# Graph convolution and attention on one core: which tiles stay plain float32, by layer, and where the row sums lie

### What is the reference?

```python
def _normalize_adj(adj):
    deg = jnp.sum(adj, axis=-1)
    dinv = jnp.power(deg + EPS, -0.5)
    return dinv[:, :, None] * adj * dinv[:, None, :]
def _gcn(x, adj_norm, W, b, act):
    z = jnp.einsum('bij,bjf->bif', adj_norm, x)
    z = jnp.einsum('bif,fo->bio', z, W) + b
    return act(z) if act is not None else z
h = _gcn(x, adj_norm, W1, b1, jax.nn.relu) + x
h = _gcn(h, adj_norm, W2, b2, jax.nn.relu) + h
h = _gcn(h, adj_norm, W3, b3, None) + h
# then, per graph: scores of all node pairs, masked by adj > 0, softmax, times adj, times h,
# relu, and a gate that mixes the result with x
```

### What does the change do?

The set of plain tiles becomes a set for each layer: 2, 6, 10 and 14 in the first as before, only 6 and 14 in the second and third, so tiles 2 and 10 are split there. The counts that waits refer to follow from it. Of the 32 row sums of the next graph 14 are issued in the second layer and 18 in the third; by the rule of before it was 17 and 15.

```diff
-NATIVE = (2, 6, 10, 14)
-SPLIT_TILES = [t for t in range(T) if t not in NATIVE]
-SPLIT_UNIT = [t not in NATIVE for _, t, _ in UNITS]
+NATIVE = ((2, 6, 10, 14), (6, 14), (6, 14))
+SPLIT_TILES = [(layer, t) for layer in range(L) for t in range(T) if t not in NATIVE[layer]]
+SPLIT_UNIT = [t not in NATIVE[layer] for layer, t, _ in UNITS]
...
-SUM_SPANS = ((1, 2, 32), (2, 4, 29))
-SUM_AT = [u for layer, first, end in SUM_SPANS for u in range(layer * UL + first, layer * UL + end)]
-SUMMED_BY = {u: DEG_UNITS * (i + 1) // len(SUM_AT) for i, u in enumerate(SUM_AT)}
+SUM_SPANS = ((1, 2, 32, 0, 14), (2, 2, 31, 14, DEG_UNITS))
+SUMMED_BY = {layer * UL + u: done + (upto - done) * (u - first + 1) // (end - first)
+             for layer, first, end, done, upto in SUM_SPANS for u in range(first, end)}
...
-    return layer * len(SPLIT_TILES) + sum(1 for s in SPLIT_TILES if s <= t)
+    return sum(1 for s in SPLIT_TILES if s <= (layer, t))
...
-            xs = xs_full if t in NATIVE else xs_hi
+            xs = xs_full if t in NATIVE[layer] else xs_hi
...
-            if t in NATIVE:
+            if t in NATIVE[layer]:
                 return
...
-            if h == 0 and t in NATIVE:
+            if h == 0 and t in NATIVE[layer]:
                 pe.wait_ge(s_xhi, L * T * b + layer * T + t + 1)
             elif h == 0:
-                pe.wait_ge(s_xlo, L * len(SPLIT_TILES) * b + split_tiles(layer, t))
+                pe.wait_ge(s_xlo, len(SPLIT_TILES) * b + split_tiles(layer, t))
...
-            if t in NATIVE:
+            if t in NATIVE[layer]:
```

More of the change, by code:

```diff
@@ L997, in pool_layers @@
                     pool.wait_ge(s_xhi, L * T * b + (L - 1) * T + (g + 1) * TG)
-                    pool.wait_ge(s_xlo, L * len(SPLIT_TILES) * b + split_tiles(L - 1, (g + 1) * TG - 1))
+                    pool.wait_ge(s_xlo, len(SPLIT_TILES) * b + split_tiles(L - 1, (g + 1) * TG - 1))
                     h = feat[:, g * TG:(g + 1) * TG]
```

### Where does the old version spend its time?

One profiled execution on the slowest core, in us unless ns is written; L12 is line 12 of the kernel. 1 busy time (PEld: TensorE's weight loads), 2 busy tenths in 40 slices (PEclk: granted clock), 3 DMA queues, 4 the chain that ended last, 5 costly groups with the idle time before them and its releaser, 6 DMA issues.

```text
span 2335.2 us, 26268 instructions
## 1 busy us (share of the span) xinstructions
PE 2209.4 (95%) x8422; PEld 1477.8 (63%) x8422; DVE 1838.2 (79%) x2755; ACT 1580.6 (68%) x2414; POOL 603.7 (26%) x231
## 2 busy tenths in 40 slices
PE   5799999999999999999999999999999999999997
PEld 2367665776666765766657766576666776567754
DVE  3578789877797788987889867988779778898754
ACT  0278675877758777686776867678675877655474
POOL 2101271013600155001630126201370015500164
PEclk9899999999999999999999999999999999999999
DMA  9725385533754358452774537554385534830001
GB/s 199 144 73 171 86 177 132 179 129 99 170 143 164 127 127 173 125 171 103 159 161 141 167 91 165 139 168 146 91 179 126 180 122 121 174 88 1 25 23 42
DMA packets 382296, 303.83 MB, mean 130 GB/s; under 512 B 25680, under 2 KB 349392, under 8 KB 382160
## 3 DMA queue, kind: packets, MB, share of 16 engines
q1 hardware_dynamic: 364880, 294.29, 48.1%
q10 hardware_dynamic: 17280, 7.87, 1.5%
HBM read 276.89 MB, written 25.17 MB: 129 GB/s over the span
## 4 chain that ended last, share of the span: by engine, by line
PE 79%; DVE 12%; SPq 3%; issue 2%; ACT 1%; POOL 1%; DMA 1%; DVEq 0%; POOLq 0%; ACTq 0%
PE ps_z L977 17%; PE ps_z L865 12%; PE ps_z L872 10%; PE ps_z L874 10%; PE ps_z L876 10%; PE ps_e L961 4%; PE ps_e L963 4%; PE ps_e L965 4%; DVE a_lo L671 4%; PE ps_e L887 3%; SPq L374 3%; DVE adj_t L615 2%; DVE prob L799 2%; PE ps_z L936 1%; PE ps_e L935 1%
## 5 line engine op out<-in xcount | busy, mean ns | idle before, releaser
L671 DVE TENSOR_TENSOR a_lo<-adj_t,a_hi 128x1024 fp32r<-128x1024 f32 x576 | 696.2, 1233 | 93.9 <-ACT a_hi L477 92.1
L477 ACT ACTIVATE a_hi<-adj_t 128x1024 fp32r<-128x1024 f32 x512 | 533.1, 1052 | 196.7 <-PE ps_z L876 195.9
L1011 POOL TENSOR_TENSOR prob<-prob,adj_t 128x2048 f32<-128x2048 f32 (+1 forms) x128 | 479.0, 3742 | 260.7 <-ACT prob L587 260.7
L977 PE MATMUL ps_z<-prob,h_norm 128*128 128x512 f32 x1024 | 459.6, 593 | 11.6 <-issue 10.4
L872 PE MATMUL ps_z<-a_hi,xs_lo 128*128 128x512 f32 x1152 | 422.7, 448 | 48.7 <-DVE a_lo L671 30.3
L874 PE MATMUL ps_z<-a_hi,xs_hi 128*128 128x512 f32 x1152 | 359.1, 393 | 0.0
L876 PE MATMUL ps_z<-a_lo,xs_hi 128*128 128x512 f32 x1152 | 355.8, 390 | 0.0
L865 PE MATMUL ps_z<-adj_t,xs_full 128*128 128x512 f32 x768 | 354.0, 592 | 0.0
L1000 POOL TENSOR_TENSOR feat<-feat,bias 128x512 f32<-128x512 f32 x32 | 59.7, 1866 | 1048.3 <-DVE xs_lo L656 1022.4
L977 PEld LDWEIGHTS ps_z<-prob,h_norm 128*128 128x128 f32 x1024 | 193.1, 190 | 215.4 <-issue 206.0
L872 PEld LDWEIGHTS ps_z<-a_hi,xs_lo 128*128 128x128 f32 x1152 | 207.1, 189 | 159.9 <-issue 124.8
(11 more groups left out here) (85 smaller groups left out, 2197.3 us busy)
## 6 DMA issues: line engine op xcount, KB each, us to landing
deg_rows<-in_adj_dram SPq DMA_DIRECT2D x224, 512.0 KB, 4.5
stage<-in_adj_dram SPq DMA_DIRECT2D x896, 128.0 KB, 3.2
first<-in_adj_dram SPq DMA_DIRECT2D x64, 256.0 KB, 7.5
feat<-in_x_dram SPq DMA_DIRECT2D x64, 128.0 KB, 3.6
x_dram<-feat SPq DMA_DIRECT2D x32, 256.0 KB, 2.3
h_dram<-h_rows SPq DMA_DIRECT2D x40, 192.0 KB, 2.1
h_in<-h_dram ACTq DMA_DIRECT2D x120, 64.0 KB, 3.2
x_back<-x_dram SPq DMA_DIRECT2D x40, 192.0 KB, 2.9
```

The lines of the kernel that those rows point to most:

```text
L477: nc.scalar.activation(a_hi[BUFFER[u]][:], half_columns(t, h), ACT.Copy).then_inc(s_hi_act, 1)
L671: nc.vector.tensor_tensor(a_lo[BUFFER[u]][:], half_columns(t, h), a_hi[BUFFER[u]][:].bitcast(F32), ALU.subtract).then_inc(s_lo, 1)
L977: last = nc.tensor.matmul(ps_z[g], h_norm[t % 2][:], natural(prob[t % RINGC][:], g), start=t == 0, stop=t == T - 1)
L1011: nc.gpsimd.tensor_tensor(r, r, adj_t[:, t, cols], ALU.mult).then_inc(s_prob, 1)
```

### How fast was the old version?

| what | before |
|---|---|
| median of 3 executions | 2336.68 us (2336.63 to 2339.92) |
| profiled execution, its time and its span | 2337.07 us, span 2335.2 us |
| TensorE (matmul) busy | 2209.4 us (95%) |
| VectorE busy | 1838.2 us (79%) |
| ScalarE busy | 1580.6 us (68%) |
| GpSimd busy | 603.7 us (26%) |
| chain that ended last | TensorE 79%, VectorE 12%, the rest under 4% each |
| TensorE waits for `a_lo` of VectorE | 30.3 us in 30 waits |

### Did it help?

Change in run time: +0.51%.

The changed kernel takes 2350.2 us (median of six executions, 2349.39 to 2351.95) against 2338.3 us before on the same chip: 11.9 us more, a ratio of 1.0051 (95% interval 1.0040 to 1.0062).

What follows compares the result with a forecast made beforehand. TensorE was taken to bound the second and third layers; tile 2 losing 0.8 us and tile 10 gaining 0.7, with hand-over, add 0.1 to 0.2 us a layer, some 3 us over 16 layers: 2340 us, between 2331 and 2348.

Steps and rivals of the forecast that it cites:

- TensorE set the pace: Second and third layers: TensorE bounds them, busy 50.33 us of a 51.60 us stretch, VectorE 43.41 and ScalarE 43.12.
- tile 10 would gain: Late in the second and third layers, where VectorE idles: splitting tile 10 saves its full 0.70 us a layer.
- tile 2 would lose: Behind the epilogues: two more `a_lo` make TensorE wait 1.5 us against 0.70 saved, so each layer loses 0.8 us.
- this hand-over: Passing work between engines, included in the net 0.1 to 0.2 us more in each second and third layer.
- some 3 us over 16 layers: Second and third layers of eight graphs: tile 2's loss and tile 10's gain net 0.1 to 0.2 us more each.
- The named way to a slower kernel: Third layer: ScalarE rises to about 50 us and loses its lead; 1 us lost in seven graphs gives 2347 us.

### Why was the prediction wrong?

The main cause of the 11.9 us: splitting tile 2 in the second and third layer lengthens them, because TensorE then waits for VectorE, which there still works off the epilogues of the layer before. Alone it made the kernel 23.5 us slower (2361.48 us). Splitting tile 10 made it 14.7 us faster (2323.31 us), which gave back only part. Of the loss 8.5 us, 1.06 in each third layer, come from one collision of VectorE with GpSimd, and they are what the forecast of 3 us lacked.

- That TensorE set the pace before, that tile 10 would gain and that tile 2 would lose was right. The busy times that the forecast took for those of a third layer (TensorE 50.33 us, VectorE 43.41, ScalarE 43.12) were read from a stretch that begins 13.35 us ahead of that layer. From its first matmul to its late weight matmul (the first matmul with the layer's weights behind its last unit) they were 50.44, 40.08 and 37.29 of 51.13 us, which leaves the reading as it is. Tile 10 was forecast to gain 0.70 us a layer and gained 0.82 in the second and 0.76 in the third.
- Tile 2 was forecast to lose 0.8 us in each layer. In the second layer it lost 1.05. The forecast let TensorE take up the last `a_lo` ahead of tile 6 as soon as it ends; in the changed kernel it took it up 0.21 us later (449.43, the end being 449.22), as the unit ahead of it, held up itself, took 1.47 us to the next unit's start (447.96 to 449.43) instead of 1.36; the forecast had up to 0.1 us for this hand-over. The two tiles together cost the second layer 0.22 us, close to the forecast 0.1 to 0.2; that is partly luck, since the 0.25 us by which tile 2's loss was too small and the 0.12 by which tile 10's gain was too small cancel in part.
- The step that failed is "some 3 us over 16 layers": the slack of VectorE, the time by which its last `a_lo` ahead of tile 6 was early, was read in a second layer, 1.46 us, and taken for the third layers too, with no term for GpSimd. In a third layer of the kernel before it was 0.42 us. There GpSimd adds the last bias to the features while VectorE makes the low parts of the features, and one `xs_lo` stands still until the add ends (1.40 us instead of 0.34). Before, the slack hid that; with two more `a_lo` of 1.13 us ahead of tile 6 it came out in full, so tile 2 lost 2.10 us there, and the two tiles 1.28 instead of 0.2, in each of eight graphs.
- That this is the cause was shown by holding the bias adds back until VectorE has a lead. With nothing else altered the changed kernel took 2339.61 us (1.0009 of before, 1.0000 to 1.0018), the second of TensorE's two new waits ahead of tile 6 fell from 1.27 to 0.20 us, and the third layer lost 0.22 us as the second does. Over all graphs its second and third layers are 3.1 us longer than before, which is the forecast's "some 3 us": the forecast was that of a kernel without the collision. That its time also lands on the forecast 2340 us has luck in it, as the start of the attention part took 4.4 us less than before in its trace (last section).
- The named way to a slower kernel was another: that ScalarE would lose its lead in the third layer, through four more `a_hi` and three more sums, some 7 us, and that the kernel would take 2347 us. The measured 2350.2 us lie near that, but for another reason. With the changed kernel's sums laid as before, its second and third layers stayed as long as with the change (51.94 and 52.39 us against 51.94 and 52.41). ScalarE's busy time in the third layer did rise, from 37.29 to 44.01 us of 52.41, but TensorE waits there for VectorE, whose timeline has no idle time from the epilogues to the last `a_lo` ahead of tile 6 (485.40 to 502.20 us).

The trace of the changed kernel shows the collision in both directions. The add that began at 496.76, during an `a_lo` (496.54 to 497.76), took 2.16 us, and the one at 479.85, beside an epilogue instruction that reads PSUM, 1.30. And the `xs_lo`, which began at 497.67 during the add, ended 0.15 us behind it. This agrees with the Trainium skill, "SBUF — State Buffer", section "Who interferes with whom": a VectorE instruction with two inputs in SBUF contends with a GpSimd instruction that reads SBUF. By the same page of the Trainium skill, section "Summary: rules for kernel authors", the second of the two to issue blocks until the first finishes. With the adds held back the order was not that simple: the add began at 506.37, the next `a_lo` went ahead of it in its usual time (1.24 us from 507.48), and only the one behind stood still until the add ended (508.80 to 510.96, the add to 509.88). The cost moved with the add and did not vanish: four `a_lo` beside it took 5.75 us instead of 4.62.

### What carries over to other kernels?

Read the slack that a change will use up in each kind of stage that it touches, not in one of them: before the change TensorE reached tile 6 18.95 us after the start of either layer (429.53 to 448.48 and 481.25 to 500.20), yet VectorE had 1.46 us to spare in one and 0.42 in the other. An instruction that takes four times its usual time in the timeline (1.39 us instead of 0.34) is a debt that slack hides; look for the engine that ended just before it did. And try the parts of a change one by one: here one of two tiles gained 14.7 us and the other lost 23.5.

### What did the runs show of the hardware that was not expected?

Right at the start of the attention part TensorE ran for some 3 us at half its clock in some graphs and not in others, within one execution. By stretch, in the changed kernel, the same place in the second and fourth graph (the column behind GpSimd's is the granted clock):

```profile
556.70:559.70 3.00, 3.00 (x12) 2.15 (x13) 2.78 (x5) 0.92 (x4) 1.09 (x1) 1.00 0.76 196
...
1115.20:1118.50 3.30, 3.30 (x9) 2.53 (x8) 2.76 (x6) 2.24 (x3) 0.00 (x0) 0.50 1.07 238
```

The granted clock is 1.00 (2.4 GHz) in one and 0.50 (1.2 GHz) in the other, and the instructions are the same. Ahead of both TensorE had nearly stood still alike: of the 2 us before it took up work again (554.7 to 556.7 and 1112.1 to 1114.1) it was busy for 0.20. From the first score matmul to the first that multiplies by `prob` (the gather) the second graph took 12.8 us without the fall and the fourth 14.2 us with it. Over the eight graphs this stretch took 107.0 us in the kernel before, 108.2 in the changed kernel, 105.3 with tile 10 alone split, 103.8 with tile 2 alone, and 102.6 or 102.7 in the changed kernel with the row sums laid as before or with the bias adds held back. With the sums laid as before that is 5.6 us less than in the changed kernel, while the work begins 2.2 us later there (its first weight matmul at 146.8 us, 144.6 in the changed kernel). The difference of these two is 3.4 us, and the two spans differ by 3.3. The falls need not belong to a kernel, as each left one trace here: of ten executions of the kernel with the adds held back one had a mean granted clock of 0.991 (2337.19 us) and another 0.988 (2343.29 us). Why some graphs are spared was not tried and stays open.
